# Dense blocks in couples of pairs, norm scaling on ScalarE, and one more bank in G1: a graph kernel on one core

## The chip, the core and the metric

The kernel runs on one NeuronCore of a Trainium2 chip. Each engine executes its own queue of instructions in program order: TensorE (PE; its weight loads are shown as PEld), VectorE (DVE), ScalarE (ACT), GpSimd (POOL) and SyncE (SP, which here issues DMAs). They meet at semaphores. The metric is the device time of one execution in microseconds (us), of which the median of several runs is taken.

## What is computed

Two graph networks over 50,000 nodes of 128 features and 12,500 edges, each followed by a residual sum and a layer norm:

```python
def _cheb_layer(h, src, dst, dinv, W, b):
    agg = segment_sum((h * dinv)[src], dst)
    return concatenate([h, -(agg * dinv)]) @ W + b
# L0: tanh(cheb) 128->256, three times tanh(cheb) 256->256 with W2, cheb 256->128
# L1: three times
    msg = relu(h[src] + edge_attr @ Wl[i] + bl[i])
    h = (h + segment_sum(msg, dst)) @ W[i] + b[i]
    h = where(h >= 0, h, 0.01 * h)
x = layernorm(x + L0(x));  x = layernorm(x + L1(x))
```

## The kernel before

**Two kinds of work.** Most nodes receive no edge. For them every layer is a dense product of their own row. This *dense* work runs over 98 blocks of 512 nodes, taken as 49 pairs `k`, each with blocks `q` = 0 and 1. The nodes that do receive edges are computed again in 25 *edge blocks* of 512 edge slots, layer by layer. Phases L1 to L5 are L0's five layers and G1 to G3 are L1's three. Each phase gathers its rows with indirect DMAs from GpSimd (L879), so it can begin only when the table of the phase before is stored.

**The dense work of the second network** is `gin(k, sub, q)`. In sub 0 PE turns the block (four transposes) and ACT copies it to `y_t[q]`. In subs 1 to 3 PE multiplies (L1013), ACT adds the bias (L1257), and DVE takes the leaky maximum (L1661). In sub 4 PE turns back and DVE adds the residual (L1666), into the tile that was loaded. Its bank is `mm[q][0]` (`gin_bank`). So a pair is ten slots, and two blocks are in flight.

**The norm** of a pair (`norm2`) is on DVE: `bn_stats` of eight tiles (L1587), 14 more short steps on 128x8 values, each behind a semaphore of the one before, and eight `tensor_scalar` of 128x128 that subtract the mean and scale (L1615). Then SP stores, and `out_done` adds one to `pairs_out`. The norm of edge rows in L5 and G3 (`norm_slots`) does its statistics on DVE too, but its scaling on ACT (L1381), which waits for `s_shift` (L1640).

**What sets the order.** `whole_plan` writes one list of pieces, and each engine runs its part of it in that order. Pairs 0 to 19 of `gin` lie inside the first network's dense work. Pairs 20 to 48 are 290 slots, of which 230 have the pieces of L5, G1, G2 and G3 spread among them (`spread`, with weights SLOTS where a phase is under way and GAP at its ends). The last 60 slots, six pairs, have nothing beside them: the *tail*. `with_norms` puts one step of a pair's norm, or three of the edge rows', behind each piece. When the next norm begins, or a load needs the buffer, what is left is put at once. At the end come 25 `scatter` pieces: GpSimd writes the edge rows into the output, four DMAs a block, and waits in each until enough pairs are stored (`pairs_out`), since those hold old values for the same nodes.

**In G1** an edge block needs its own rows too. PE turns them (`turn(pb, own[q])`) into bank `pb`, the bank into which `back` turns the rows that go out; ACT empties both.

## Times and profile before

| | us |
|---|---|
| median of 3 runs | 3108.41 (3106.94 to 3113.32) |
| the profiled execution, its own time | 3105.48 |
| its span in the trace | 3103.7 |
| busy in the span: PE, DVE, ACT, POOL | 2814.2, 1986.5, 1902.8, 1371.6 |

"Busy" counts an engine's instructions, not its waits. PEclk is the clock that TensorE was granted, as a share of 2.4 GHz; 0.5 is 1.2 GHz. "Idle before" is the time an engine stood still ahead of an instruction, with what released it. The stretches used below are L5 (2172 to 2357), G1 (2401 to 2584), G2 (2612 to 2752), G3 (2793 to 2972), with a gap between each two in which the next phase's rows are stored and gathered, and the tail (2990 to 3076).

### The profile page before, as it was taken

The page shows a single profiled execution, that of the slowest core. Times are in us where ns is not written, and L with a number is a line of the kernel's source. Part 1 is how long each engine was busy: PE and PEld are TensorE (multiplying, and loading weights), DVE is VectorE, ACT ScalarE, POOL GpSimd, SP SyncE. Part 2 cuts the span into 40 slices and gives each one's busy share as a digit, 9 for nine tenths or more (in the row PEclk, how much of TensorE's full clock was granted, in tenths as well). Part 3 has the DMA queues.
Part 4 walks back from the last instruction along what each step waited for, and adds up shares of the span by engine and source line. Part 5 has one row for each costly group of instructions (what it writes and reads, how often), then busy time and mean ns, then how long its engine had stood idle before and what let it go on. Part 6 is the DMA issues. An engine that isn't in the chain of part 4 may idle for free. (4 is left out here: it accounts for less than half of the span.)

```text
span 3103.7 us, 37813 instructions
## 1 busy us (share of the span) xinstructions
PE 2814.2 (91%) x11458; PEld 1837.7 (59%) x11458; DVE 1986.5 (64%) x5289; ACT 1902.8 (61%) x3226; POOL 1371.6 (44%) x1339
## 2 busy tenths in 40 slices
PE   8789999999999999999999998999886988987664
PEld 5556666666666655578767776777443554543321
DVE  4777666676666733266656664565787657777765
ACT  5456666666666677667766766776555666765542
POOL 0006777777770000144324423341653554756584
PEclk9899999999999999999999999999998999998877
DMA  2232222235452265456646664665774777974432
GB/s 71 73 92 58 75 53 59 69 87 165 144 157 73 62 208 198 165 190 209 216 151 215 205 197 162 207 214 187 238 232 135 229 233 210 310 236 141 131 103 75
DMA packets 462534, 483.52 MB, mean 156 GB/s; under 512 B 45564, under 2 KB 378641, under 8 KB 462330
## 3 DMA queue, kind: packets, MB, share of 16 engines
q1 hardware_dynamic: 414332, 388.95, 40.3%
q0 software_dynamic: 48000, 92.14, 10.6%
q8 instruction: 94, 1.54, 0.2%
q14 instruction: 108, 0.88, 0.1%
HBM read 251.34 MB, written 229.80 MB: 155 GB/s over the span
## 5 line engine op out<-in xcount | busy, mean ns | idle before, releaser
L879 POOL DMA_INDIRECT got<-h_tab,h_idx x400 | 414.0, 1035 | 997.8 <-DMA h_tab<-new_rows 525.5
L1240 ACT ACTIVATE h_t<-mm,b_s 128x512 f32<-128x512 f32 x784 | 494.8, 683 | 430.8 <-PE mm L1013 429.5
L1013 PE MATMUL mm<-h_t,w_s 128*128 128x512 f32 x1176 | 532.9, 594 | 1.1 <-ACT h_t L1240 1.1
L1653 DVE TENSOR_TENSOR low<-h_t,high 128x1024 fp32r<-128x1024 f32 x196 | 238.9, 1219 | 366.6 <-ACT high L1244 366.4
L1013 PEld LDWEIGHTS mm<-h_t,w_s 128*128 128x128 f32 x1176 | 216.8, 192 | 225.3 <-issue 220.1
L1013 PE MATMUL mm<-high,w_hi 128*128 128x512 f32 (+1 forms) x784 | 344.8, 440 | 0.0
L1013 PE MATMUL mm<-high,w_lo 128*128 128x512 f32 (+1 forms) x784 | 310.3, 396 | 0.0
L1661 DVE SCALAR_TENSOR_TENSOR y_t<-y_t 128x512 f32<-128x512 f32 x294 | 201.8, 686 | 153.0 <-ACT y_t L1257 151.4
L879 POOL DMA_INDIRECT got<-g_tab,g_idx x200 | 216.7, 1083 | 166.3 <-DMA g_tab<-new_rows 66.5
L1013 PE MATMUL mm<-y_t,wg_s 128*128 128x512 f32 (+1 forms) x348 | 199.5, 676 | 89.3 <-DVE y_t L1661 75.2
L1681 DVE TENSOR_TENSOR_SCAN agg<-keep,agg,pa 128x512 f32<-128x512 bf16 x125 | 159.7, 1278 | 145.4 <-PE pb L1003 144.7
L1013 PE MATMUL mm<-low,w_hi 128*128 128x512 f32 (+1 forms) x784 | 215.6, 397 | 9.8 <-DVE low L1653 9.8
L884 POOL DMA_INDIRECT node_tab<-scatter_val,scatter_idx x100 | 105.2, 1052 | 254.4 <-DVE src_idx L1527 224.2
L1289 ACT ACTIVATE scaled<-got,coef 128x256 f32<-128x256 f32 (+1 forms) x500 | 202.0, 484 | 16.6 <-DMA got<-h_tab,h_idx 16.6
L1244 ACT ACTIVATE high<-h_t 128x1024 fp32r<-128x1024 f32 x196 | 207.2, 1057 | 6.2
L1311 ACT ACTIVATE agg_hi<-agg 128x1024 fp32r<-128x1024 f32 x75 | 79.5, 1060 | 171.7 <-DVE agg L1681 171.7
L1013 PEld LDWEIGHTS mm<-low,w_hi 128*128 128x128 f32 x784 | 147.7, 189 | 47.7 <-DVE low L1653 12.2
L1013 PEld LDWEIGHTS mm<-high,w_hi 128*128 128x128 f32 x784 | 148.4, 189 | 45.3 <-issue 16.3
L1013 PEld LDWEIGHTS mm<-high,w_lo 128*128 128x128 f32 x784 | 148.3, 189 | 44.8 <-issue 16.3
L1257 ACT ACTIVATE y_t<-mm,bg_s 128x512 f32<-128x512 f32 (+1 forms) x174 | 117.4, 677 | 72.4 <-PE mm L1013 71.5
L1693 DVE TENSOR_TENSOR state_lo<-state,state_hi 128x1024 fp32r<-128x1024 f32 x75 | 91.8, 1225 | 105.0 <-ACT state_hi L1303 105.0
L1013 PEld LDWEIGHTS mm<-y_t,wg_s 128*128 128x128 f32 x348 | 62.7, 210 | 156.9 <-DVE y_t L1661 116.8
(231 smaller groups left out, 6414.8 us busy)
## 6 DMA issues: line engine op xcount, KB each, us to landing
state_x<-new SPq DMA_DIRECT2D x100, 512.0 KB, 5.1
h_tab<-new_rows SPq DMA_DIRECT2D x100, 512.0 KB, 6.0
state<-state_x SPq DMA_DIRECT2D x100, 512.0 KB, 4.3
g_tab<-new_rows SPq DMA_DIRECT2D x100, 256.0 KB, 4.2
x_t<-in_x_turned SPq DMA_DIRECT2D x97, 256.0 KB, 4.3
y_in<-y_tab SPq DMA_DIRECT2D x69, 256.0 KB, 4.3
...
```

The source lines that it names most:

```text
L879: pool.indirect_dma_start(out=to, out_offset=None, in_=table, in_offset=bass.IndirectOffsetOnAxis(ap=index, axis=0)).then_inc(done, 16)
L884: pool.indirect_dma_start(out=table, in_=of, in_offset=None, out_offset=bass.IndirectOffsetOnAxis(ap=index, axis=0)).then_inc(done, 16)
L1013: last = pe.matmul(to[:, 0:cols], w, m, start=begin and i == 0, stop=end and i == len(weights) - 1)
L1240: last = act.activation(h_t[q][:, i, 0:c], mm[q][i][:, 0:c], ACT.Tanh, bias=bias[:, i:i + 1])
L1244: last = act.activation(high[q][:, :, 0:c], h_t[q][:, :, 0:c], ACT.Copy)
L1257: act.activation(y_t[q][:, 0:c], bank[:, 0:c], ACT.Identity, bias=bg_s[:, sub - 1:sub]).then_inc(u_ready, 1)
L1289: last = act.activation(scaled[q][:, j, 0:width], got[q][:, j, 0:width], ACT.Copy, scale=coef[:, t:t + 1])
L1311: act.activation(agg_hi[q][:, :, :], agg[q][:, :, :], ACT.Copy).then_inc(agg_high, 1)
L1653: dve.tensor_tensor(out=low[q][:, :, 0:c], in0=h_t[q][:, :, 0:c], in1=high[q][:, :, 0:c].bitcast(f32), op=ALU.subtract).then_inc(h_low, 1)
L1661: dve.scalar_tensor_tensor(out=y_t[q][:, 0:c], in0=y_t[q][:, 0:c], scalar=SLOPE, in1=y_t[q][:, 0:c], op0=ALU.mult, op1=ALU.max).then_inc(g ...
L1681: last = dve.tensor_tensor_scan(agg[q][:, i, :], keep[:, SB * b:SB * (b + 1)], msg[q] if ph in GIN else bank[:, :], agg[1 - q][:, i, SB - ...
L1693: dve.tensor_tensor(out=state_lo[q][:, :, :], in0=state[q][:, :, :], in1=state_hi[q][:, :, :].bitcast(f32), op=ALU.subtract).then_inc(stat ...
```

## The change

- **Couples.** From pair `COUPLED` = 35 on, two pairs run together, as 20 slots: each sub takes four blocks, the second pair with `z_t` and banks `mm[q][1]`. One norm is made for both, on 128x16 values.
- **ScalarE scales.** For all pairs from 20 on DVE ends the norm with one step that makes `d_shift`, and ACT scales (`scale_out`, eight activations a pair). DVE, before it writes 1/std anew, waits for the scaling of the norm before.
- **G1's own turn** goes to a bank of its own, `ob` = `mm[0][1]`. ACT empties it, and the chain's bank, ahead of the message's relu.
- **Weights.** At the end of a phase (last two blocks) the pieces of L5, G1 and G2 weigh 0.1 of a slot and those of G3 0.4. L5, G1 and G2 are spread over pairs 20 to 34 (150 slots), G3 over the first 80 slots of the couples. The tail is again 60 slots, now three couples.

```diff
+COUPLED = PAIRS - 14
+DRAINED = {L1: 0.5, L2: 0.5, L3: 0.5, L4: 0.5, L5: 0.1, G1: 0.1, G2: 0.1, G3: 0.4}
+DRAIN = 2
...
+def couple_slot(k, at):
+    sub, at = divmod(at, 4)
+    out = [("gin", k + at // 2, sub, at % 2)]
+    if (sub, at) == (0, 0):
+        out.append(("norm2", k - 1 if k == COUPLED else k - 2))
+    if sub == 3 and at in (0, 2) and k + 2 < PAIRS:
+        out.append(("load_y", k + 2 + at // 2))
+    if (sub, at) == (4, 3) and k + 2 == PAIRS:
+        out.append(("norm2", k))
+    return out
...
-            steps[what] = [(what, k, i) for i in range(NORM_STEPS + 2)]
+            pairs = together(k) if what == "norm2" else [k]
+            scaled = what == "norm2" and k >= EARLY
+            steps[what] = [(what, k, i) for i in range(NORM_STEPS + (1 if scaled else 2))]
+            steps[what] += [("scale_out", p, q) for p in pairs for q in range(2)] if scaled else []
...
-                steps[what] += ([("out_done", k - 1)] if k else []) + [("store_out", k)]
+                steps[what] += [("out_done", p) for p in (together(k - 1) if k else [])]
+                steps[what] += [("store_out", p) for p in pairs]
...
-    slots = [(gin_slot(k, at), []) for k in range(EARLY, PAIRS) for at in range(10)]
-    plan += spread(sparse_parts((L5, *GIN)), slots[:-TAIL_SLOTS])
+    plan += spread(sparse_parts((L5, G1, G2)), [(gin_slot(k, at), []) for k in range(EARLY, COUPLED) for at in range(10)])
+    slots = [(couple_slot(k, at), []) for k in range(COUPLED, PAIRS, 2) for at in range(20)]
+    plan += spread(sparse_parts((G3,)), slots[:-TAIL_SLOTS])
...
-        gin_bank = lambda k, q: (pc, pd)[q] if k < EARLY else mm[q][0]
+        gin_bank = lambda k, q: (pc, pd)[q] if k < EARLY else mm[q][1 if second(k) else 0]
+        y_tile = lambda k, q: z_t[q] if second(k) else y_t[q]
...
-        cb = mm[1][1]
+        cb, ob = mm[1][1], mm[0][1]
...
-                        wait(pe, chain_rows_ready, b - 2)
-                        turn(pb, own[q], ST, SR)
...
+                        turn(ob, own[q], ST, SR)
...
+            def scale_out(k, q):
+                _, tiles, rows = dense_blocks(k)[q]
+                act.wait_ge(z2_scales, norm_number(k) - EARLY + 1)
+                tile = y_in[q][y_place(k)[0]]
+                for j in range(tiles):
+                    c = (2 * together(k).index(k) + q) * DT + j
+                    last = act.activation(tile[:rows, j, :], tile[:rows, j, :], ACT.Identity,
+                                          bias=d_shift[:rows, c:c + 1], scale=d_rstd[1][:rows, c:c + 1])
+                last.then_inc(ln2_done, 1)
...
+                if i == 4 and k >= EARLY:
+                    dve.wait_ge(ln2_done, 2 * k)
```

**PE in the middle of G1** (`scaled` holds the own rows, `w1_s` the chain's new ones, `pd` and `pb` the banks of the turn back). Before:

```order
L1008 MATMUL pd<-ident,new0 128x128 x4
L1008 MATMUL pb<-ident,w1_s 128x128 x4
L1013 MATMUL mm00<-y_t0,wg_s 128x512
L1003 MATMUL pb<-ident,scaled1 128x128 x4
L1003 MATMUL mm11<-ident,got1 128x128 x4
L1183 MATMUL pa<-state_hi1,state_lo0 128x512
L1185 MATMUL pa<-ident,got1 128x128 x4
```

and with the change:

```order
L1053 MATMUL pd<-ident,new0 128x128 x4
L1053 MATMUL pb<-ident,w1_s 128x128 x4
L1058 MATMUL mm10<-y_t1,wg_s 128x512
L1048 MATMUL mm01<-ident,scaled1 128x128 x4
L1048 MATMUL mm11<-ident,got1 128x128 x4
L1232 MATMUL pa<-state_hi1,state_lo0 128x512
L1234 MATMUL pa<-ident,got1 128x128 x4
```

The own turn stands at the same place behind the turn back, in `mm01` instead of `pb`.

**DVE in the tail**, from the sums that end a pair (or couple) to the next leaky maximum. Before, with the last seven short steps of one norm, its scaling, and the next statistics:

```order
L1666 TENSOR_TENSOR x_t10<-mm10,x_t10 128x512
L1575 SCALAR_TENSOR_TENSOR d_rstd1<-d_b1,d_rstd1 128x8
L1572 SCALAR_TENSOR_TENSOR d_a1<-d_rstd1 128x8
L1574 TENSOR_TENSOR d_b1<-d_a1,d_var1 128x8
L1575 SCALAR_TENSOR_TENSOR d_rstd1<-d_b1,d_rstd1 128x8
L1572 SCALAR_TENSOR_TENSOR d_a1<-d_rstd1 128x8
L1574 TENSOR_TENSOR d_b1<-d_a1,d_var1 128x8
L1575 SCALAR_TENSOR_TENSOR d_rstd1<-d_b1,d_rstd1 128x8
L1615 TENSOR_SCALAR y_in01<-y_in01,d_mean1,d_rstd1 128x128 x4
L1615 TENSOR_SCALAR y_in11<-y_in11,d_mean1,d_rstd1 128x128 x4
L1587 BN_STATS d_stats1<-x_t00 128x6 x4
L1587 BN_STATS d_stats1<-x_t10 128x6 x4
```

and with the change:

```order
L1745 TENSOR_TENSOR y_in01<-mm00,y_in01 128x512
L1745 TENSOR_TENSOR y_in11<-mm10,y_in11 128x512
L1745 TENSOR_TENSOR x_t00<-mm01,x_t00 128x512
L1745 TENSOR_TENSOR x_t10<-mm11,x_t10 128x512
L1649 BN_STATS d_stats1<-y_in01 128x6 x4
L1649 BN_STATS d_stats1<-y_in11 128x6 x4
L1649 BN_STATS d_stats1<-x_t00 128x6 x4
L1649 BN_STATS d_stats1<-x_t10 128x6 x4
L1652 TENSOR_TENSOR d_a1<-d_stats1 128x16
```

The scaling and the burst of short steps have gone from here; the statistics are of sixteen tiles.

**ACT in the tail**, with the change, around the first block's sub 3, to which the load of the next couple pulls all that is left of the norm:

```order
L1306 ACTIVATE z_t1<-mm11,bg_s 128x512
L1306 ACTIVATE y_t0<-mm00,bg_s 128x512
L1422 ACTIVATE x_t01<-x_t01,d_shift,d_rstd1 128x128 x4
L1422 ACTIVATE x_t11<-x_t11,d_shift,d_rstd1 128x128 x4
L1422 ACTIVATE y_in00<-y_in00,d_shift,d_rstd1 128x128 x4
L1422 ACTIVATE y_in10<-y_in10,d_shift,d_rstd1 128x128 x4
L1306 ACTIVATE y_t1<-mm10,bg_s 128x512
L1306 ACTIVATE z_t0<-mm01,bg_s 128x512
```

where there stood before only

```order
L1257 ACTIVATE y_t0<-mm00,bg_s 128x512
L1257 ACTIVATE y_t1<-mm10,bg_s 128x512
L1253 ACTIVATE y_t0<-mm00 128x512
L1253 ACTIVATE y_t1<-mm10 128x512
L1257 ACTIVATE y_t0<-mm00,bg_s 128x512
L1257 ACTIVATE y_t1<-mm10,bg_s 128x512
```

The sixteen scalings now stand between the first block's bias and the second's.

## Rows read from the trace of the kernel before

**Rows 1.** The page's busy times, and the granted clock in 40 slices.

```profile
PE 2814.2 (91%) x11458; PEld 1837.7 (59%) x11458; DVE 1986.5 (64%) x5289; ACT 1902.8 (61%) x3226; POOL 1371.6 (44%) x1339
...
PEclk9899999999999999999999999999998999998877
```

**Rows 2.** Stretches from L5 to the tail: busy us by engine, granted clock, DMA.

```profile
core 0: us, PE busy (x) PEld busy (x) DVE busy (x) ACT busy (x) POOL busy (x), PEclk, DMA share, GB/s
2172.00:2357.00 185.00, 152.41 (x579) 84.08 (x578) 149.68 (x459) 102.48 (x231) 95.97 (x100) 0.94 0.74 224
2401.00:2584.00 183.00, 164.66 (x744) 95.88 (x743) 108.41 (x247) 121.97 (x222) 88.36 (x83) 0.98 0.74 222
2612.00:2752.00 140.00, 139.32 (x573) 78.69 (x572) 109.10 (x258) 101.21 (x177) 100.65 (x88) 0.99 0.96 297
2752.00:2793.00 41.00, 32.28 (x120) 15.71 (x119) 33.67 (x106) 22.63 (x37) 23.87 (x24) 1.00 0.62 176
2793.00:2972.00 179.00, 130.04 (x419) 66.20 (x418) 129.92 (x429) 92.10 (x183) 109.38 (x110) 0.84 0.45 132
2990.00:3076.00 86.00, 56.84 (x158) 23.99 (x158) 61.33 (x230) 34.92 (x59) 57.11 (x66) 0.87 0.28 89
```

**Rows 3.** One cycle of the tail (start us, us, engine, instruction, idle before).

```profile
3034.07 0.69 DVE L1666 TENSOR_TENSOR y_in<-mm,y_in 128x512 f32<-128x512 f32 x1
...
3034.68 0.16 DVE L1575 SCALAR_TENSOR_TENSOR d_rstd<-d_b,d_rstd 128x8 f32<-128x8 f32 x1
...
3036.12 2.14 DVE L1615 TENSOR_SCALAR y_in<-y_in,d_mean,d_rstd 128x128 f32<-128x128 f32 x8
...
3038.18 1.64 DVE L1587 BATCH_NORM_STATS2 d_stats<-y_in 128x6 f32<-128x128 f32 x8
...
3039.73 0.68 DVE L1661 SCALAR_TENSOR_TENSOR y_t<-y_t 128x512 f32<-128x512 f32 x1
...
3040.46 1.98 PE L1013 MATMUL mm<-y_t,wg_s 128*128 128x512 f32 x4 [3.02 <-DVE y_t L1661]
...
3041.63 0.69 ACT L1257 ACTIVATE y_t<-mm,bg_s 128x512 f32<-128x512 f32 x1 [3.46 <-PE mm L1013]
```

**Rows 4.** Timeline of G3 around the norm of four edge blocks.

```profile
2850.76 6.26 ACT L1381 ACTIVATE last_rows<-last_rows,s_shift,d_rstd 128x128 f32<-128x128 f32 x16 [8.10 <-DVE s_shift L1640]
...
2874.71 3.19 DVE L1587 BATCH_NORM_STATS2 d_stats<-last_rows 128x6 f32<-128x128 f32 x16
...
2884.41 6.26 ACT L1381 ACTIVATE last_rows<-last_rows,s_shift,d_rstd 128x128 f32<-128x128 f32 x16 [7.35 <-DVE s_shift L1640]
...
2891.27 0.69 DVE L1661 SCALAR_TENSOR_TENSOR y_t<-y_t 128x512 f32<-128x512 f32 x1 [6.90 <-ACT y_t L1257]
```

**Rows 5.** Waits in the stretch of G3 (us in total, times, longest).

```profile
PE mm L1013 <- DVE y_t L1661: 32.7, 8, 7.7
```

**Rows 6.** Waits in the stretch of G1.

```profile
PE pb L1003 <- ACT new_rows L1362: 17.0, 22, 1.5
```

**Rows 7.** GpSimd's first gather of G2.

```profile
2596.22 1.27 POOL L879 DMA_INDIRECT got<-g_tab,g_idx  x1 [43.57 <-DMA g_tab<-new_rows]
```

**Rows 8.** Timeline of the end: last sum, last store, last scatters.

```profile
3075.57 0.55 DVE L1666 TENSOR_TENSOR y_in<-mm,y_in 112x384 f32<-112x384 f32 x1
...
3085.14 1.20 SPq L752 DMA_DIRECT2D out_x<-y_in  x2
...
3089.47 0.96 POOL L884 DMA_INDIRECT out_x<-last_rows,scatter_idx  x1 [2.26 <-SPq L759]
...
3093.26 0.96 POOL L884 DMA_INDIRECT out_x<-last_rows,scatter_idx  x1 [0.31 <-issue]
```

**Rows 9.** GpSimd: last gather, first scatter, end of the unbroken stream.

```profile
2934.66 0.94 POOL L879 DMA_INDIRECT got<-g_tab,g_idx  x1 [0.30 <-issue]
...
2936.18 1.00 POOL L884 DMA_INDIRECT out_x<-last_rows,scatter_idx  x1 [0.16 <-issue]
...
3060.39 0.96 POOL L884 DMA_INDIRECT out_x<-last_rows,scatter_idx  x1 [0.30 <-issue]
```

**Rows 10.** One form of scaling activation, from 2000 us on.

```profile
L1381 ACT ACTIVATE last_rows<-last_rows,s_shift,d_rstd 128x128 f32<-128x128 f32 x100 | 39.2, 479 | 51.0 <-DVE s_shift L1640 51.0
```

More of the change, by code:

```diff
@@ L101, in gin_slot @@
     out = [("gin", k, at // 2, at % 2)]
-    if at == 9 and k + 1 in (EARLY, PAIRS):
+    if at == 9 and k + 1 == EARLY:
         out.append(("norm2", k))
@@ L140, in sparse_parts @@
             inside = any(p[0] in ("in", "mm", "back") and p[2] in range(BLOCKS) for p in part)
-            yield [p for p in part if 0 <= p[2] < BLOCKS], (SLOTS if inside else GAP)[ph]
+            drain = any(p[0] == "back" and p[2] >= BLOCKS - DRAIN for p in part) or not any(
+                p[0] in ("in", "mm", "back") and p[2] < BLOCKS - DRAIN for p in part)
+            yield [p for p in part if 0 <= p[2] < BLOCKS], (GAP if not inside else DRAINED if drain else SLOTS)[ph]
 def spread(parts, slots):
@@ L592, in slot_rows, with linear_count, norm_number @@
             return table[base:base + EP, :].rearrange("(b j p) f -> b p j f", j=ST, p=SR)[b]
+        def linear_count(k, sub, q):
+            pairs = together(k)
+            return 6 * pairs[0] + 2 * len(pairs) * (sub - 1) + 2 * pairs.index(k) + q + 1
+        def norm_number(k):
+            return k if k < COUPLED else COUPLED + (k - COUPLED) // 2
         def split_layers(k):
@@ L1083, in gin @@
                 else:
-                    pe.wait_ge(g_ready, 6 * k + 2 * (sub - 2) + q + 1)
+                    pe.wait_ge(g_ready, linear_count(k, sub - 1, q))
                 if sub < 4:
-                    product(bank, [wg_s[:, sub - 1, :]], [y_t[q][:, 0:c]], c).then_inc(g_mm, 1)
+                    product(bank, [wg_s[:, sub - 1, :]], [y_tile(k, q)[:, 0:c]], c).then_inc(g_mm, 1)
                 else:
-                    turn_back(bank, y_t[q], tiles, rows).then_inc(z2_turned, 1)
+                    turn_back(bank, y_tile(k, q), tiles, rows).then_inc(z2_turned, 1)
             def mm_block(ph, b, i):
@@ L1262, in come_in @@
                 q = n % 2
[L1263 to L1267 removed]
+                if ph == L1:
                     act.wait_ge(turned, n + 1)
@@ L1272, in come_in @@
                     act.wait_ge(chain_turned, b + 1)
+                    wait(act, mm_done, 2 * (n - 1))
+                    act.activation(res[q][:, :], ob[:, :], ACT.Copy).then_inc(copied, 1)
                     wait(act, chain_mm, b - 1)
                     act.activation(chain_in[q], cb[:, :], ACT.Copy).then_inc(chain_copied, 1)
+                if ph in GIN:
+                    act.wait_ge(turned, n + 1)
+                    act.wait_ge(scanned, n - 1)
+                    act.activation(msg[q], pa[:, :], ACT.Relu).then_inc(msg_done, 1)
             def scale(ph, b):
@@ new lines, in norm1, with norm2 @@
+                scale_rows(0, *mine[i - NORM_STEPS], z_tile(k, i - NORM_STEPS), ln1_done)
+            def norm2(k, i):
+                mine = [(p, *block) for p in together(k) for block in dense_blocks(p)]
+                tiles = [y_in[q][y_place(p)[0]] for p, q, _, _ in mine]
+                if i == 0:
+                    for p, q, _, _ in mine:
+                        dve.wait_ge(z2_ready, 2 * p + q + 1)
+                if i == 4 and k >= EARLY:
+                    dve.wait_ge(ln2_done, 2 * k)
+                if i < NORM_STEPS:
+                    norm(1, norm_number(k), i, [block[1:] for block in mine], lambda q: tiles[q])
+                    return
+                dve.wait_ge(norm_link[1], NORM_STEPS * (norm_number(k) + 1))
+                if k >= EARLY:
+                    c = slice(0, len(mine) * DT)
+                    dve.scalar_tensor_tensor(out=d_shift[:, c], in0=d_mean[1][:, c], scalar=-1.0, in1=d_rstd[1][:, c],
+                                             op0=ALU.mult, op1=ALU.mult).then_inc(z2_scales, 1)
+                    return
+                scale_rows(1, *mine[i - NORM_STEPS][1:], tiles[i - NORM_STEPS], ln2_done)
```

63 lines of the change are left out of this document (33 added, 30 removed).

## The prediction

> **What bounds the kernel now.** I read the page first: PE is busy 91% of the span, and its clock stands at 0.8 or below in the last four of 40 slices [rows 1]. That the change begins at pair 20 means that nothing ahead of 2172 us moves, so I asked for busy times by stretch [rows 2]. The reader is to see three kinds of stretch there. In G2 PE is busy 139.3 of 140 us: only fewer PE instructions could shorten it. In G1 it is busy 164.7 of 183. In G3 (130 of 179) and in the tail (57 of 86) no engine is full, and the clock is down to 0.84 and 0.87. There a chain between engines sets the pace, and a timeline has to say which.
>
> In the tail one pair takes 13.8 us: the sum of one block at 3034.07, that of the block three pairs later at 3075.57 [rows 3, 8], 41.5 / 3. Inside the cycle DVE never rests between 3034.07 and 3040.4: sum, short steps, 2.14 us of scaling, 1.64 us of statistics, then the leaky maximum of sub 1. PE waited 3.02 us for that one, and ACT 3.46 for PE [rows 3]. So DVE's norm stands in the path of the tail.
>
> In G3 the period is 33.65 us for four edge blocks (2850.76 to 2884.41). ACT stands still for 7.35 us until DVE has `s_shift`, then scales for 6.26, and DVE waits 6.90 for what comes behind that [rows 4]. PE waits 32.7 us in all for leaky maxima there [rows 5]. These stalls come from the edge rows' norm, which the change leaves as it is.
>
> In G1 PE waits 22 times, 17.0 us in all, until ACT has emptied bank `pb` [rows 6]. That is nearly all of the 18.3 us in which PE isn't busy there.
>
> **The change, part by part.** The sum is made against the profiled execution: 3103.7 us of span, 3105.5 of its own time, which is 2.9 below the median of the runs.
>
> *G1's bank.* PE's 22 waits for `pb` go. ACT's order changes too (own copy, chain copy, relu), but it can begin as soon as the chain's rows are turned, while PE makes the message, so the relu should not come later. What is late next is ACT: busy 122 of 183 us [rows 2], and it gets eight scalings for each of four pairs. Bounds: all 17 us, or nothing if the wait is only handed to the next bank. I take 12, nearer the first, since ACT has a third of its time free.
>
> *Scaling on ACT.* DVE's eight operations took 2.14 us a pair [rows 3]. Sixteen of ACT's take 6.26 [rows 4], so eight take 3.1. In G2 PE is full, and DVE and ACT are at 109 and 101 of 140 us: nothing is gained. ACT there first waits for DVE's last step and then scales, some 1.5 + 3.1 us in which what is queued behind it (copies, biases) stands. Between a dense block's product and its next one lie two slots. Some 45 slots lie in the 140 us, so that is 6.2 us, against a round trip of 2.7 (product 1.0, bias 0.69, maximum 0.68, signals between them). So a pause of 3.5 us is covered and 1.1 may not be. I take 0, nearest to PE's full row; the bounds are 0 and +4 for four pairs. In L5 DVE is the fuller one (150 of 185): a gain of 2, bounds 0 and 5.
>
> *Gaps between phases and their weights.* The next phase's gathers start when the last rows have landed: GpSimd had waited 43.6 us for it before G2 [rows 7]. With the small weights a phase's last pieces come two to three slots earlier, and the gap before G3 is filled with couples. Some 1.4 us a slot, twice, less what those slots cost later (0.7): −3 in all. The cover is thin: in the gap pairs the ScalarE queue now holds 3.1 us of scaling between the copies of the two blocks. Bounds −8 and +4.
>
> *G3.* One couple falls on two groups of edge blocks. DVE loses per pair the 2.14 us of scaling and, because a couple has one norm, half of its 14 short steps of 0.20, 1.4. ACT gains 3.1. The two stalls of each group, 7.35 and 6.26 us, stay. Of the other 20 us DVE is on the path for some and ACT for others. If all of DVE's went: −3.5 a group; if the four blocks in flight also fill the hole of 6.90 in part: −5; if ACT's 3.1 lands on the path while DVE's does not: +1.5. I take −2, nearest to DVE, which is the busier one (130 to 92 us), and for five groups −10, with −25 and +8 as ends.
>
> *The tail.* One round with four blocks, counted from the end of the first block's bias in sub 3. DVE makes the leaky maximum (0.69) and the last five short steps (1.0): 1.7. The load of the next couple has pulled all sixteen scalings to this place: ACT 6.3, until 8.0. Then three biases at 0.72: 10.2. Then DVE's last maximum, four sums at 0.69 and sixteen statistics (3.2): 16.9. Then four maxima with a short step each, 3.6, for sub 1: 20.5. PE needs 1.1 and ACT 0.7 for the first block of sub 2, its maximum is covered by the row of four, and sub 3's first bias is ready some 2.6 us after it: 23.1. Two pairs took 27.7, so a couple gains 4.6. The last couple has no load behind it, so its scalings fall into sub 4, where ACT has nothing else: 20.5, a gain of 7.2. Together 4.6 + 4.6 + 7.2 = 16.4, taken as −16. Ends: −25 (sixteen scalings wholly covered, DVE's 18 us a couple as the pace) and −5 (the clock at 1.2 GHz after ACT's hole, which makes four products 3.4 us longer in each round).
>
> *The end.* The last sum ended at 3076.1, the last store was issued at 3085.14, the last scatter block began at 3089.47 and GpSimd was done at 3094.2 [rows 8]; the span ended 9.5 later. Now the last norm is of fifteen tiles: 1.5 us more of statistics, and 5.9 of ACT's scaling, one after the other, instead of 1.97 by DVE. That is +6. `out_done` of pair 47 now stands behind the store of pair 48, so two scatter blocks wait for the end instead of one. Block 23 takes 5.3 us from E+16 (E is the end of the last sum), and block 24 follows: +2 more. Sum +8, bounds +5 and +11.
>
> *The sum.* −2 (L5) −3 (gaps) −12 (G1) ±0 (G2) −10 (G3) −16 (tail) +8 (end) = −35. So the span is 3068.7, its execution 3070.5, and the median of runs 3073.4.
>
> **A rule against it.** The change gives ACT tiles of 128 columns, of which one takes 479 ns alone [rows 10] and 0.39 in a row, while one bias of 512 columns takes 0.69. The Trainium skill, page "VectorE: DVE Perf Modes", section "The TRN2 errata — SBUF-src ops pay a fixed extra latency per instruction", says that such operations pay a fixed time each, whatever their width, and that work should be cut into 512 elements or more. By it sixteen pieces are the wrong form for ScalarE. Its figure, 224 cycles plus the width at 1.2 GHz, gives an estimate of 293 ns a piece and 4.7 us for sixteen, and with that the tail would be 5 us shorter than in my sum. The trace agrees in kind and not in size: the measured 6.26 us decides, and the sum goes by it.
>
> **The rivals.**
> 1. *The scatters become the bound.* After the last gather (2935.6) GpSimd wrote 23 blocks without a break to 3061.4, 5.4 us a block [rows 9]. All 25 need 136 us, and then come 9.5: the end can't lie nearer to the last gather than 146 us. It is 168 now, and 168 − 16 + 8, with what G3 saves behind that gather, 157. If G3 and G1 give their larger ends (−25 and −17), the last gather is at some 2897 and the tail's −25 is cut off by the scatters: 2897 + 146 = 3043, or 3048 as a median. For it: PE, DVE and ACT all have room in G3. Against it: the two stalls are still there.
> 2. *ScalarE takes DVE's place.* In G3 and the tail the scaling stands in one piece in front of three biases; if the blocks in flight don't cover it, those two stretches keep their time, and only L5, gaps and G1 gain: −17 + 8, 3099. For it: a pause of 13.6 us by the same engine already rules G3. Against it: in the tail DVE is the one that is waited for.
> 3. *The bank in G1 only hands its wait on*, to the chain's bank or to ACT: G1 gives 0 and the rest stands, 3085. For it: PE's wait was for an engine, not for the bank alone.
> 4. *Slower.* ACT's wait for `z2_scales` and its scaling are exposed in the 15 pairs outside the couples, 1.5 + 3.1 us each, where no stall is now: 15 × 4.6 = +69, on −35: 3142. It decides from half of that on, 2.3 us a pair. For it: every engine runs in order, and ACT feeds both PE and DVE. Against it: the slots between a product and its successor.
>
> **How the numbers follow.** The forecast, a gain of 35 with its terms roughly as they are, has 0.52; its own range is 3060 to 3087. Rival 1 has 0.14, rival 2 0.14, rival 3 0.12, and rival 4 0.08, of which half only to the point where it eats the gain. Predicted 3073. The range from 3046 to 3100 leaves out rival 4 and the far ends of the others, some 0.15. A measurement of this kernel can tell about 0.2%, 6.2 us, from no change. Faster by more than that: forecast, rivals 1 and 3 and most of 2, 0.87. Within it: 0.06. Slower: 0.07.
>
> **What would show it.** G1: no wait of PE for `new_rows` on the own turn, and 25 blocks in some 171 us. G2 unchanged at 140. G3: the two stalls as before, a period of some 31.5. The tail: 23 us from couple to couple, an idle PE of some 4 to 5 us at ACT's sixteen scalings, and DVE no longer ahead of PE. The end: some 36 us from the last sum to the span's end instead of 28. It is wrong if PE waits in G2 for copies behind `scale_out` (rival 4), if G1 stays at 183 (3), if a couple takes 27 us (2), or if GpSimd has no break ahead of its last two blocks (1).

## The result, and the profile after

The changed kernel takes 3072.4 us in the median of 4 runs (3069.9 to 3076.4), the kernel before 3109.4 of 4 (3106.9 to 3113.3). The ratio is 0.988, with a 95% interval of 0.987 to 0.990. The profiled execution took 3071.0 us, its span 3069.2.

```profile
PE 2780.1 (91%) x11458; PEld 1843.9 (60%) x11458; DVE 1917.0 (62%) x4968; ACT 1981.7 (65%) x3457; POOL 1366.0 (45%) x1339
...
PEclk9899999999999999999999999999999999997777
```

PE's busy time fell from 2814.2 to 2780.1 us with the same 11458 products [rows 1]. That is the first thing to see: no product was taken out, and yet 34 us of busy time went. The clock of the last four slices is 0.7, where it was 0.8 and 0.7.

The stretches that answer to [rows 2], in the order L5, G1, G2, G3, tail:

```profile
2156.00:2341.00 185.00, 148.85 (x573) 83.28 (x572) 145.04 (x442) 107.31 (x244) 95.34 (x99) 0.96 0.73 224
2385.00:2548.00 163.00, 155.91 (x740) 95.34 (x739) 96.06 (x211) 133.50 (x259) 87.26 (x82) 1.00 0.82 246
2577.00:2727.00 150.00, 141.85 (x573) 79.34 (x572) 99.69 (x219) 114.52 (x217) 95.24 (x88) 0.97 0.91 277
2762.00:2953.00 191.00, 136.57 (x424) 70.47 (x423) 120.96 (x352) 111.44 (x235) 114.69 (x116) 0.79 0.46 132
2953.00:3036.00 83.00, 51.57 (x184) 29.66 (x182) 58.72 (x208) 52.04 (x106) 66.44 (x77) 0.81 0.31 101
```

In G1 PE is busy 156 of 163 us, where it was 165 of 183. G2's stretch has become 150 us with PE at 142, where PE was full in 140. In G3, in a stretch 12 us longer, ACT is busy 19 us more, and PE has a clock of 0.79 instead of 0.84.

For the stages I took fixed marks from the traces: the last residual sum of the first network, the starts of the 25 edge-attribute products of G1, G2 and G3, and the end of the last sum. This table carries the rest of the text (us; "first" runs to the last residual sum of the first network):

| | first | L5, gap | G1 | gap | G2 | gap | G3 | to last sum | end | span |
|---|---|---|---|---|---|---|---|---|---|---|
| before | 2165.3 | 228.6 | 183.2 | 30.6 | 135.6 | 29.9 | 189.6 | 113.3 | 27.6 | 3103.7 |
| after | 2149.1 | 229.2 | 162.8 | 31.7 | 145.7 | 23.8 | 201.4 | 92.2 | 33.2 | 3069.2 |
| e1, before +352 B | 2151.2 | 231.7 | 179.8 | 30.6 | 139.0 | 29.9 | 189.4 | 112.2 | 27.4 | 3091.2 |
| e3, after +32 B | 2162.4 | 231.7 | 162.8 | 32.5 | 145.7 | 24.4 | 200.9 | 90.9 | 33.3 | 3084.6 |
| e5, e1 + bank | 2152.1 | 230.9 | 155.9 | 30.5 | 136.6 | 30.8 | 191.3 | 112.3 | 27.5 | 3067.7 |
| e4, after without bank | 2151.2 | 231.8 | 195.7 | 33.0 | 143.1 | 23.9 | 201.4 | 91.9 | 33.2 | 3105.3 |
| e6, after, DVE scales | 2156.7 | 231.7 | 156.5 | 29.3 | 137.7 | 22.8 | 191.9 | 91.8 | 31.6 | 3049.9 |
| e7, after without couples | 2148.3 | 231.6 | 162.8 | 32.5 | 145.8 | 34.2 | 197.3 | 119.3 | 26.8 | 3098.5 |
| e8, after, attributes early | 2154.0 | 232.9 | 162.8 | 32.5 | 140.7 | 23.7 | 195.2 | 94.3 | 33.2 | 3069.4 |
| e9, after, old weights | 2155.3 | 232.4 | 161.7 | 33.8 | 139.6 | 27.5 | 198.4 | 95.2 | 33.2 | 3077.0 |
| e11, e6 + spread norm | 2147.5 | 230.3 | 156.6 | 28.5 | 136.9 | 22.8 | 174.1 | 95.9 | 31.7 | 3024.3 |

Three columns of the first two lines were in no term of the prediction or had another sign: the first network is 16 us shorter, G2 is 10 longer and G3 12 longer.

**G1.** The wait of PE for `new_rows` [rows 6] isn't in the list any more. The longest waits of DVE and ACT in the stretch are now

```profile
DVE agg L1760 <- ACT scaled L1325: 44.7, 23, 4.8
...
ACT new L1387 <- PE pc L1058: 22.3, 19, 1.6
```

The first of them was there before, too (46.7 us).

**G3.** Waits of PE and ACT in its stretch:

```profile
PE pa L1232 <- ACT state_hi L1436: 41.8, 10, 7.2
ACT last_rows L1442 <- DVE s_shift L1718: 30.4, 5, 8.7
```

The wait of [rows 5], PE's for a leaky maximum, isn't in the list any more. PE waits 41.8 us for `state_hi` instead: the ACT copy of the edge attributes, which in ACT's queue stands behind one of two scalings, the couple's (L1422) or the edge rows' (L1442). ACT's timeline in this stretch shows the first:

```profile
2825.80 6.26 ACT L1442 ACTIVATE last_rows<-last_rows,s_shift,d_rstd 128x128 f32<-128x128 f32 x16 [8.74 <-DVE s_shift L1718]
...
2844.22 1.65 ACT L1422 ACTIVATE y_in<-y_in,d_shift,d_rstd 128x128 f32<-128x128 f32 x4 [0.84 <-DVE d_shift L1692]
2845.77 0.66 ACT L1306 ACTIVATE y_t<-mm,bg_s 128x512 f32<-128x512 f32 x1
2846.34 1.63 ACT L1422 ACTIVATE y_in<-y_in,d_shift,d_rstd 128x128 f32<-128x128 f32 x4
2847.88 0.57 ACT L1325 ACTIVATE scaled<-pa 128x512 f32<-128x512 f32 x1
2848.36 1.63 ACT L1422 ACTIVATE x_t<-x_t,d_shift,d_rstd 128x128 f32<-128x128 f32 x4
...
2850.46 1.64 ACT L1422 ACTIVATE x_t<-x_t,d_shift,d_rstd 128x128 f32<-128x128 f32 x4
...
2852.57 0.61 ACT L1436 ACTIVATE state_hi<-new 9x512 fp32r<-9x512 f32 x1
```

and this is the second, at the next group of edge blocks, on all engines:

```profile
2864.31 6.26 ACT L1442 ACTIVATE last_rows<-last_rows,s_shift,d_rstd 128x128 f32<-128x128 f32 x16 [3.14 <-DVE s_shift L1718]
...
2871.17 0.69 DVE L1740 SCALAR_TENSOR_TENSOR y_t<-y_t 128x512 f32<-128x512 f32 x1 [6.90 <-ACT y_t L1306]
...
2872.09 0.61 ACT L1436 ACTIVATE state_hi<-new 9x512 fp32r<-9x512 f32 x1
...
2872.75 0.79 PE L1232 MATMUL pa<-state_hi,state_lo 9*128 9x512 f32 x1 [6.35 <-ACT state_hi L1436]
```

The 6.26 us of edge scaling and the 6.90 us in which DVE stands are those of [rows 4]. From 2791.99 to 2935.32 ACT begins such a scaling every 35.8 us on the mean, where it was 34.3 before. The four distances are 33.8, 38.5, 34.0 and 37.0 us: the two long ones are those in which the four pieces of 1.6 us for the couple stand.

**G2** has a wait that wasn't there:

```profile
PE pa L1232 <- ACT state_hi L1436: 7.4, 5, 3.2
```

**The tail**, which answers to [rows 3], from one couple's sums to the next and the last:

```profile
2993.18 1.28 DVE L1745 TENSOR_TENSOR x_t<-mm,x_t 128x512 f32<-128x512 f32 x2
...
3008.57 0.17 DVE L1692 SCALAR_TENSOR_TENSOR d_shift<-d_mean,d_rstd 128x16 f32<-128x16 f32 x1
...
3008.78 3.18 ACT L1422 ACTIVATE x_t<-x_t,d_shift,d_rstd 128x128 f32<-128x128 f32 x8 [1.72 <-DVE d_shift L1692]
...
3011.87 3.17 ACT L1422 ACTIVATE y_in<-y_in,d_shift,d_rstd 128x128 f32<-128x128 f32 x8
...
3014.95 0.67 ACT L1306 ACTIVATE y_t<-mm,bg_s 128x512 f32<-128x512 f32 x1
...
3016.39 1.12 PE L1053 MATMUL mm<-ident,y_t 128*128 128x128 f32 x4 [7.05 <-DVE y_t L1740]
...
3017.46 1.28 DVE L1745 TENSOR_TENSOR y_in<-mm,y_in 128x512 f32<-128x512 f32 x2
...
3033.53 0.69 DVE L1745 TENSOR_TENSOR x_t<-mm,x_t 128x512 f32<-128x512 f32 x1
```

DVE has `d_shift` ready at 3008.7, then sixteen scalings of ACT go until 3015.0, and PE stands 7.0 us. From couple to couple 24.3 us, and 16.1 to the last.

**The end**, which answers to [rows 8]:

```profile
3034.81 1.15 DVE L1745 TENSOR_TENSOR y_in<-mm,y_in 128x512 f32<-128x512 f32 x2
...
3043.14 3.18 ACT L1422 ACTIVATE x_t<-x_t,d_shift,d_rstd 128x128 f32<-128x128 f32 x8 [2.54 <-DVE d_shift L1692]
...
3047.89 1.50 SPq L797 DMA_DIRECT2D out_x<-y_in  x2
3049.54 0.18 POOL L1020 TENSOR_TENSOR carrier<-carrier 1x1 f32<-1x1 f32 x1 [9.28 <-SPq L804]
...
3058.74 0.96 POOL L929 DMA_INDIRECT out_x<-last_rows,scatter_idx  x1 [0.31 <-issue]
```

GpSimd stands 9.28 us ahead of the last two scatter blocks, and the span ends 33.2 us behind the last sum.

### The profile page after: what moved, and what is told of

It reads as the page before. It is cut to its first block and busy times, and to the rows that moved or that the text cites. A ratio compares the mean times of both kernels' runs of the same rounds, so it can differ in the third digit from the quotient of the medians.

```text
span 3069.2 us, 37703 instructions
## 1 busy us (share of the span) xinstructions
PE 2780.1 (91%) x11458; PEld 1843.9 (60%) x11458; DVE 1917.0 (62%) x4968; ACT 1981.7 (65%) x3457; POOL 1366.0 (45%) x1339
## 5 line engine op out<-in xcount | busy, mean ns | idle before, releaser
L1740 DVE SCALAR_TENSOR_TENSOR y_t<-y_t 128x512 f32<-128x512 f32 x252 | 173.5, 688 | 160.3 <-ACT y_t L1306 158.6
L1760 DVE TENSOR_TENSOR_SCAN agg<-keep,agg,pa 128x512 f32<-128x512 bf16 x125 | 159.7, 1277 | 137.8 <-PE pb L1048 137.7
L1058 PE MATMUL mm<-y_t,wg_s 128*128 128x512 f32 x264 | 145.6, 651 | 30.3 <-DVE y_t L1740 15.6
L1772 DVE TENSOR_TENSOR state_lo<-state,state_hi 128x1024 fp32r<-128x1024 f32 x75 | 91.8, 1225 | 103.0 <-ACT state_hi L1354 103.0
L1760 DVE TENSOR_TENSOR_SCAN agg<-keep,agg,scaled 128x512 f32<-128x512 bf16 x75 | 96.2, 1282 | 86.6 <-ACT scaled L1325 85.9
L924 POOL DMA_INDIRECT got<-y_tab,y_idx x100 | 105.2, 1052 | 91.4 <-DMA y_tab<-new_rows 36.9
```

The costliest lines, as they stand in the source:

```text
L924: pool.indirect_dma_start(out=to, out_offset=None, in_=table, in_offset=bass.IndirectOffsetOnAxis(ap=index, axis=0)).then_inc(done, 16)
L1058: last = pe.matmul(to[:, 0:cols], w, m, start=begin and i == 0, stop=end and i == len(weights) - 1)
L1740: dve.scalar_tensor_tensor(out=tile, in0=tile, scalar=SLOPE, in1=tile, op0=ALU.mult, op1=ALU.max).then_inc(g_ready, 1)
L1760: last = dve.tensor_tensor_scan(agg[q][:, i, :], keep[:, SB * b:SB * (b + 1)], msg[q] if ph in GIN else bank[:, :], agg[1 - q][:, i, SB - ...
L1772: dve.tensor_tensor(out=state_lo[q][:, :, :], in0=state[q][:, :, :], in1=state_hi[q][:, :, :].bitcast(f32), op=ALU.subtract).then_inc(stat ...
```

## The experiments

Each is the kernel before or the changed one with one edit; e5 and e11 add one to the kernel of another run. Times are medians; the ratio is to the kernel before, timed on the same chip (3109 to 3112 us).

### Where the first 16 us came from

The two plans are the same for the first network. What differs there is memory: the change makes six of the norm's small tiles twice as wide (one of 192 bytes and five of 32), and with that every SBUF tile allocated after them lies 352 bytes further on. `high`, an operand of the first network's fp32r products, began at byte 195232 of each partition, which is 32 past a multiple of 64, and now begins at 195584, a multiple of 1024. So I shifted the tiles and changed nothing else.

```diff
         d_b = [sb(f"d_b{v}", [P, w]) for v, w in enumerate(widths)]
+        gap = sb("gap", [P, 88])
```

The number is 88 in e1, 8 in e2 and e3, 120 in e10 and 64 in e12, of four bytes each.

e1 is the kernel before with 352 bytes:

> The kernel before with 352 unused bytes a partition ahead of `got0`, so that this tile and all behind it stand at the addresses that they have with the change (a multiple of 64 bytes; before, 32 past one). Nothing else differs. In the changed kernel's trace the last sum of the first network came 16.2 us earlier than before, although its instructions up to there are the same. Theory A (the addresses do it): that stretch falls from 2165 to 2149 us and the whole by about 16, to 3093. Theory B (another execution, another chip): 2165 and 3109, no change.

Measured 3093.1, ratio 0.994 (0.993 to 0.996): an unused tile makes the kernel before 18 us faster, and PE's busy time falls from 2814.2 to 2793.9. e2, with 32 bytes:

> The same with 32 unused bytes: the tiles stand at multiples of 64 bytes, but not of 128. Theory A with a step of 64 bytes: 3093 as with 352 bytes. Theory A with a step of 128 or more: about 3109. Theory B: 3109.

Measured 3107.6, 0.999 (0.998 to 1.000): 3 us by the medians, at the edge of what can be told. e3, the changed kernel with 32 bytes:

> The changed kernel with 32 unused bytes at the same place, so that its tiles stand 32 past a multiple of 64 again. Theory A: the stretch up to the first network's last sum goes from 2149 back to 2165, the whole from 3072 to about 3088. Theory B: 3072.

Measured 3086.0, 0.992 (0.991 to 0.994): the changed kernel loses 14 us. e10, before with 480 bytes:

> The kernel before with an unused tile of 480 bytes a partition behind the norm's tiles, so that all tiles behind it begin at a multiple of 128 bytes, though not at one of 256 or more. Before they begin 32 bytes past a multiple of 64. The shift by 352 bytes (to a multiple of 1024) was worth 17.6 us, the one by 32 bytes (to a multiple of 64, half-way between two of 128) 3.1. Theory: the fp32r products read their operands in pieces of 128 bytes at most, so this shift is worth as much as the one by 352: 3092 to 3095. Rival: the pieces are longer (256 bytes or more), and it is worth as little as the 32 bytes: 3106 to 3109. Third case: nothing about the pieces but the distance to one certain tile decides; then some value between the two.

Measured 3105.7, 0.9985 (0.997 to 0.9995), 6 us under the kernel before on the same chip: a third of e1's gain, and nearest to the rival. e12, the changed kernel with 256:

> The changed kernel with an unused tile of 256 bytes a partition behind the norm's tiles, so that all tiles behind it begin at a multiple of 256 bytes that is not one of 512, where in the changed kernel they begin at a multiple of 1024. In the kernel before, a begin at a multiple of 128 that is not one of 256 left the products at nearly their old length. Theory: a multiple of 256 is what the fp32r products want; then nothing changes: first network 2149 to 2152 us, the product of high and w_lo 391 to 392 ns on the mean, and a median within 3 us of 3072.4. Rival: they want 512 or more; then the first network takes 2156 to 2162 us, that product 394 ns, and the median lies at 3078 to 3086.

Measured 3075.2, 0.988 (0.987 to 0.990), the same as the changed kernel: the theory's case.

The groups of instructions by line and form, from 1300 to 2140 us, show which instructions it is. Before:

```profile
L1013 PE MATMUL mm<-high,w_lo 128*128 128x512 f32 x168 | 66.5, 396 | 0.0
```

and in e1:

```profile
L1014 PE MATMUL mm<-high,w_lo 128*128 128x512 f32 x168 | 65.7, 391 | 0.0
```

| `high` begins at a multiple of | kernels | first network, us | `mm<-high,w_lo`, ns |
|---|---|---|---|
| 32 | before, e3 | 2165.3, 2162.4 | 396, 394 |
| 64 | e2 | 2165.0 | 394 |
| 128 | e10 | 2159.9 | 394 |
| 256 | e12 | 2152.5 | 391 |
| 1024 | e1, after | 2151.2, 2149.1 | 391, 392 |

The other fp32r products of this stretch shorten in the same way (`pc<-agg_lo,w_hi` from 401 to 398 ns). The plain fp32 products of `h_t` (597 and 596 ns) and the work of ACT and DVE keep their lengths. So the addresses are worth about 18 us to the kernel before (e1) and 12 to 14 to the changed one (e3), and the largest step lies between 128 and 256 bytes. Ten kernels with the tiles at a multiple of 256 have a first network of 2147.5 to 2156.7 us, 2151.8 on the mean. Against the 2164.2 of before, e2 and e3 that is 12.4, so some of the 16.2 between the two profiled executions is chance. All tiles move together in these kernels. Which of them counts, and by what mechanism, stays open.

### The bank in G1

e4 is the changed kernel with the own turn in `pb` again, and ACT's order as before:

```diff
+                        wait(pe, chain_rows_ready, b - 2)
+                        turn(pb, own[q], ST, SR)
...
-                        turn(ob, own[q], ST, SR)
...
+                if ph in (L1, G1):
+                    act.wait_ge(turned, n + 1)
+                    wait(act, mm_done, 2 * (n - 1))
+                    act.activation(res[q][:, :], pb[:, :], ACT.Copy).then_inc(copied, 1)
```

> The changed kernel with G1's own rows turned into bank pb again, with the waits and the order of ScalarE's copies of before. The bank theory (PE's 22 waits for pb, 17.0 us, were G1's loss): from the first to the last edge block of G1 183 us instead of 162.8, the whole 3092. Rival (G1 gained because scaling left DVE, or from the addresses): G1 stays below 170 us, the whole below 3080.

Measured 3108.1, 0.9993 (0.998 to 1.000), with G1 at 195.7 us: more than the theory's 3092 and 183. The wait is back, and longer than in [rows 6]; I read that as ACT's scaling, which stands in the same queue now:

```profile
PE pb L1048 <- ACT new_rows L1412: 27.5, 22, 2.7
```

e5 is e1 with the bank `ob` and ACT's new order alone.

```diff
-        cb = mm[1][1]
+        cb, ob = mm[1][1], mm[0][1]
...
-                        wait(pe, chain_rows_ready, b - 2)
-                        turn(pb, own[q], ST, SR)
...
+                        turn(ob, own[q], ST, SR)
...
+                    act.activation(res[q][:, :], ob[:, :], ACT.Copy).then_inc(copied, 1)
```

> The kernel before with the 352 unused bytes of e1 and of the change only this: G1's own rows go to a bank of their own, and ScalarE copies them and the chain's rows ahead of the relu. It is to be compared with e1 (3093, G1 179.8 us from its first to its last edge block). Theory A (the bank saves PE's own waits for pb, 17.0 us, wherever it is built in): G1 163, the whole 3076. Theory B (in e4 the bank was worth 33 us because scaling on ScalarE makes the waits for pb longer; alone it is worth less than 17, since another wait stands behind it): G1 168 or more, the whole 3081 or more.

Measured 3068.7, 0.986 (0.984 to 0.988). G1 goes from 179.8 (e1) to 155.9:

```profile
2383.00:2539.00 156.00, 154.20 (x744) 95.95 (x743) 107.03 (x249) 120.77 (x220) 95.87 (x88) 1.00 0.84 252
```

PE is full, and G1 gains more than theory A had (163). The bank and the shifted addresses together, without couples, weights or ScalarE's scaling, are as fast as the whole change. The gain of 23.9 is more than the 17.0 us of waiting. In e1 PE was idle 19.2 us of 180 and busy 160.9; in e5 idle 1.8 and busy 154.2. So 17.3 came from idle time and 6.6 from busy time, with the same number of products and the clock at 1.00 in both: 0.3 us for each of the 22 stops. The products' own lengths add up to 272.1 us in e1 and 270.2 in e5, so at most 1.9 of the 6.6 are longer products. The rest is overlap: where PE stops, neighbouring products overlap less, and the same work covers more of the time. The ends of products are modelled in these traces, so this split is rough. Both e4 and e5 move the turn and the order of ACT's copies together. What the order is worth alone isn't shown.

### ScalarE's scaling

e6 is the changed kernel, couples kept, where DVE scales again by `tensor_scalar`:

```diff
+SCALED_FROM = PAIRS + 9
...
-            scaled = what == "norm2" and k >= EARLY
-            steps[what] = [(what, k, i) for i in range(NORM_STEPS + (1 if scaled else 2))]
+            scaled = what == "norm2" and k >= SCALED_FROM
+            steps[what] = [(what, k, i) for i in range(NORM_STEPS + (1 if scaled else 2 * len(pairs)))]
...
-                scale_rows(1, *mine[i - NORM_STEPS][1:], tiles[i - NORM_STEPS], ln2_done)
+                scale_rows(1, i - NORM_STEPS, *mine[i - NORM_STEPS][2:], tiles[i - NORM_STEPS], ln2_done)
```

> The changed kernel with the norm's scaling on VectorE for all pairs again, couples and all else kept. Theory A (in G2 and G3 the scaling stands in ScalarE's queue ahead of the attribute copies for which PE then waits, 7.4 and 41.8 us; it costs there what it gives in the tail): G2 from 145.7 to about 138, G3 from 201 to 190 or less, the stretch to the last sum from 92 to about 100, the end from 33 to 29, the whole 3055 to 3065. Theory B (VectorE is what bounds G3 and the tail, and the move of the scaling is the gain): G3 over 205, the tail over 105, the whole 3085 or more.

Measured 3050.3, 0.980 (0.978 to 0.981). G1, G2 and G3 of it:

```profile
2395.00:2552.00 157.00, 156.58 (x748) 96.95 (x747) 107.55 (x248) 120.52 (x220) 88.42 (x82) 1.00 0.86 260
2582.00:2720.00 138.00, 135.71 (x561) 76.45 (x560) 106.51 (x248) 99.30 (x174) 98.56 (x86) 1.00 0.96 300
2743.00:2935.00 192.00, 142.81 (x467) 73.33 (x466) 140.68 (x427) 100.37 (x198) 122.13 (x121) 0.84 0.48 141
```

That is under the 3055 to 3065 of theory A, which had ACT's scaling as a gain of 8 us in the tail. G1 gets shorter by 6.3, G2 by 8.0, G3 by 9.5, the two gaps by 3.4, the end by 1.6. The tail stays (91.8), and L5 with its gap is 2.5 longer, which the other kernels' 228.6 to 232.9 don't tell from chance. The medians differ by 22 us, the stages from L5 on by 27, since this profiled execution had a first network 7.6 us longer, in which nothing differs. In G1 PE is full again. In G3 the wait for the attribute copy shrinks, but most of it stays:

```profile
PE pa L1233 <- ACT state_hi L1437: 26.5, 8, 6.7
PE pc L1059 <- DVE new L1790: 22.5, 8, 5.4
```

These are 49.0 us where the changed kernel has 41.8 and 11.8 for the same two. So the wait for `state_hi` isn't the work of the dense norm's scaling alone. In e7 (below), with that scaling on ACT and no couples, it is about 5 us. It comes with the couples, stands behind the edge rows' scaling too, and grows by 15 us with ACT's scaling.

e8 asks whether it is the place of one copy. It puts the attribute copy one step earlier in ACT's queue:

```diff
-        yield [("in", ph, s), ("gather", ph, s + 4), ("load", ph, s + 2), ("load_res", ph, s - 1)]
-        yield [("mm", ph, s - 1, 0), ("new", ph, s - 1, 0), ("attr", ph, s + 1), ("load_late", ph, s + 1),
+        yield [("attr", ph, s + 1), ("in", ph, s), ("gather", ph, s + 4), ("load", ph, s + 2), ("load_res", ph, s - 1)]
+        yield [("mm", ph, s - 1, 0), ("new", ph, s - 1, 0), ("load_late", ph, s + 1),
```

> The changed kernel with the copy of the edge attributes one piece earlier: before the relu of the block ahead of it, and so before the scalings that stand behind that piece. Theory A (PE's new waits for this copy, 41.8 us in G3 and 7.4 in G2, are the loss there): G3 from 201 to about 185, G2 from 145.7 to 140, the whole about 3052. Theory B (the copy is only the first of several things that stand behind ScalarE's burst; relu and bias are next): the waits for it go and others of nearly their size come, G3 over 196, the whole 3067 or more.

Measured 3072.3, 0.9875 (0.986 to 0.989): no change, as theory B had it (G3, at 195.2, is just under its 196). G2 and G3 are 5 and 6 us shorter, which this execution lost elsewhere (4.9 in the first network, 3.7 in L5 with its gap, 2.1 in the tail). In G3 the wait for the attribute copy is gone, and PE waits for two others instead, 52.7 us in all:

```profile
PE pc L1058 <- DVE new L1789: 27.9, 10, 5.9
PE pa L1232 <- ACT scaled L1325: 24.8, 7, 6.2
```

So it isn't one badly placed copy. ACT's queue, with pauses of 3 to 6 us in it, hands most of such a pause here to whoever comes next.

### The couples

e7 keeps ScalarE's scaling, the bank and the weights, and drops the couples; G3 is spread over the same last 14 pairs, and the tail is six pairs again.

```diff
-COUPLED = PAIRS - 14
+COUPLED = PAIRS
+G3_FROM = PAIRS - 14
...
-    slots = [(couple_slot(k, at), []) for k in range(COUPLED, PAIRS, 2) for at in range(20)]
+    slots = [(gin_slot(k, at), []) for k in range(G3_FROM, PAIRS) for at in range(10)]
```

> The changed kernel without couples: all pairs one after the other, two blocks in flight, one norm a pair, scaling on ScalarE; G3 over the same eighty slots. Theory A (couples are the gain of the tail, 14.7 us a pair there as in the reckoning of a pair's cycle with ScalarE's scaling between its two copies): to the last sum 92 becomes 110 or more, G3 stays near 200, the end 27, the whole about 3085. Theory B (ScalarE's scaling is the gain, couples add little): to the last sum below 100, the whole below 3075.

Measured 3100.9, 0.997 (0.996 to 0.998). So the couples are worth 28.5 us, more than the 13 of theory A (3085): the stretch to the last sum takes 119.3 us where it had 110 or more, and the gap ahead of G3 wasn't in it. The 27.1 to the last sum and the 10.4 of the gap ahead of G3 are their gain, and 4.1 in G3 and 6.4 at the end are their price. Without them PE waits for the leaky maximum again, as in [rows 5]:

```profile
PE mm L1059 <- DVE y_t L1741: 32.2, 9, 6.5
```

Four kernels make a square of it (e5 has the old weights, which e9, below, shows to be worth nothing that can be told): DVE scaling in pairs 3068.7 (e5), DVE in couples 3050.3 (e6), ACT in pairs 3100.9 (e7), ACT in couples 3072.4 (after). ScalarE's scaling costs 32 us with two blocks in flight and 22 with four. The couples gain 18 with DVE scaling and 28 with ACT, which fits that they cover a part of the pause that ACT's scaling makes.

### The weights

e9 is the changed kernel where the last two blocks of a phase weigh as much as the others.

```diff
-DRAINED = {L1: 0.5, L2: 0.5, L3: 0.5, L4: 0.5, L5: 0.1, G1: 0.1, G2: 0.1, G3: 0.4}
+DRAINED = SLOTS
```

> The changed kernel with one edit: the last two blocks of a phase weigh as much as the others again (0.4 and 0.1 of a slot become the full weight). Theory of the prediction: the small weights bring a phase's last pieces two to three slots earlier and were worth 3 us in the gaps, so that without them the gap ahead of G2 and the gap ahead of G3 grow by 1 to 3 us each while the phases themselves lose as much or more in length, and the median goes from 3072.4 to 3073 to 3078. Rival: what the gaps gain is paid back inside the phases, because the last pieces are then denser, and the median stays within 3 us. Second rival: the 9.5 us that G3 lost with ScalarE's scaling and the -6 us of the gap ahead of G3 are one and the same shift of pieces; then G3 gets shorter and its gap longer by the same amount and the sum of the two stays at 225 us.

Measured 3073.2, 0.987 (0.985 to 0.989): nothing that can be told. The gaps grow by 2.1 and 3.7 us, as the theory had it, and G2 and G3 shrink by 6.1 and 3.0. The first rival holds: what the gaps gain is paid in the phases.

### A faster kernel

e11 is e6 with one more edit. The norm of four edge blocks is no longer flushed as a burst when an edge block's rows come up, but goes out two short steps behind each piece, and the scaling of one edge block behind each.

```diff
     def begin(what, at):
+        if what == "norm_slots" and not (at[0] in NORMED and ((at[1] + 1) % GROUP[at[0]] == 0 or at[1] + 1 == BLOCKS)):
+            return
         put(what, None)
...
-            put("norm_slots", 3)
+            put("norm_slots", (1 if steps["norm_slots"][0][0] == "scale_rows" else 2) if steps["norm_slots"] and steps["norm_slots"][0][1] == G3 else 3)
```

> The changed kernel with the scaling of the dense norms on VectorE (as in the fastest one so far, 3050.3) and one more edit: the norm of four edge blocks is no longer pushed out as one burst whenever an edge block's rows are ready, but put out two short steps behind each piece, and the ScalarE scaling of one edge block (four activations) behind each piece. Theory: in G3 the stalls of ScalarE for s_shift (7.4 to 8.1 us a group, 40 us in all) and the 6.26 us of sixteen scalings in one piece hold up the copies behind them; spread out, the first shrinks to under 3 us a group and the second to four pieces of 1.6, of which each is covered: G3 goes from 191.9 to 170 to 182 us and the whole to 3030 to 3042. L5, whose groups are of two blocks and only stop being flushed early, changes by less than 3 us. Rival: the chain of one edge block's steps (gather, message, scan, product, turn back) sets the 33.6 us a group, and the stalls only fill its holes: G3 stays above 188 and the whole at 3046 to 3051.

Measured 3027.7 (3022.2 to 3031.0), 0.973 (0.971 to 0.975), a little under the theory's range and 23 us under e6. G3 takes 174.1 us instead of 191.9, and the rest of the difference isn't told from chance. ACT's timeline in the middle of it, which answers to [rows 4]:

```profile
2801.65 1.65 ACT L1445 ACTIVATE last_rows<-last_rows,s_shift,d_rstd 128x128 f32<-128x128 f32 x4 [0.31 <-DVE s_shift L1721]
...
2804.29 3.17 ACT L1445 ACTIVATE last_rows<-last_rows,s_shift,d_rstd 128x128 f32<-128x128 f32 x8
...
2807.85 1.63 ACT L1445 ACTIVATE last_rows<-last_rows,s_shift,d_rstd 128x128 f32<-128x128 f32 x4
...
2832.56 1.65 ACT L1445 ACTIVATE last_rows<-last_rows,s_shift,d_rstd 128x128 f32<-128x128 f32 x4 [1.89 <-DVE s_shift L1721]
```

The stall ahead of `s_shift` is 0.3 and 1.9 us where it was 6.9 to 8.7 in e6, and the scaling is in pieces with biases and copies between. A part of the stall was handed on: in the stretch of G3 ACT waits 55.7 us for the product `pc`, where it was 32.9 in e6. How much of the 17.8 us is the stall and how much the smaller pieces, one edit for both can't tell. From 2771.43 to 2896.47 a group takes 31.3 us, where e6 took 34.2 (2781.46 to 2918.08, four groups).

## Why the prediction was right and where it was wrong

The predicted time was 3073 and the measured one 3072.4, but the terms don't agree with the stages. That the sum came out is luck: 16 us from the addresses and 13.5 more than forecast in G1 and the tail stand against 32 that G2 and G3 took beyond it.

| term | predicted | measured in the two traces | by the runs |
|---|---|---|---|
| addresses, first network | 0, not seen | −16.2 | −12 to −18 for the whole kernel (e1, e3) |
| L5 and both gaps | −5 | −4.4 (+0.6, +1.1, −6.1) | weights ±0 in all (e9) |
| G1 | −12 | −20.4 | bank −24, scaling on ACT +6 (e1, e5, e6) |
| G2 | 0 | +10.1 | scaling on ACT +8 (e6) |
| G3 | −10 | +11.8 | scaling on ACT +9.5 (e6) |
| tail | −16 | −21.1 | couples (e7) |
| end | +8 | +5.6 | fifteen tiles, one block more |
| sum | −35 | −34.6 | |

- **"Nothing ahead of 2172 us moves"** was the first step that failed. It is true of the plan and wrong of the time. With the addresses spoiled the change gives 25 us (e3: 3086), inside the range but well short of the forecast.
- **G1.** The mechanism was right (e4 and e5 switch it on and off), its size was not. "Bounds: all 17 us" was no bound: a stop cost 0.3 us more than its wait here. And rival 3 is refuted, since e5 gains 24 us by the bank and the order of ACT's copies. What PE still waits for in G1, 6.1 us for the chain's rows in `z_t`, goes with ACT's scaling (e6).
- **G2, "a pause of 3.5 us is covered".** This step failed. I worked out the cover for a dense block (two slots) and not for the edge blocks, whose attribute copy and message stand in the same queue. The wait that shows it is `PE pa <- ACT state_hi`. Of the 10 us, e6 gives back 8. That is the mechanism of rival 4. Its size in the 15 pairs outside the couples is 14 us (L5 to G2, after against e6), 0.9 a pair instead of 4.6. The small weights may hold another part, since G2 is 139.6 in e9.
- **G3, "nearest to DVE, which is the busier one".** The sign was wrong. Taking work from DVE gained nothing (given back, G3 is 9.5 us shorter in e6), and the period went to 35.8 us instead of 31.5. The end of +8 was passed too, with +11.8, of which the 9.5 that e6 gives back are ACT's scaling. The rest isn't told apart; a part of it is work that only moved, since 59 slots of dense work lie within G3 now and 55 before, and the gap ahead is 6.1 shorter. "The two stalls stay" was right in the main; the one for `s_shift` went from 38.2 to 30.4 us in all. The busy times said "DVE 130, ACT 92"; the timeline said that the two wait for each other in turn, ACT for `s_shift` and then DVE behind ACT's scaling [rows 4], so that ACT's part is as much on the path as DVE's. I had both.
- **The tail.** The couple's round was 24.3 us for 23.1 (PE's hole 7.0 instead of 4 to 5), and the last one 16.1 for 20.5. In the last couple ACT's scaling is out of the round altogether, and PE is busy 7.00 of 7.00 us from 3026 to 3033, with a block every 0.86 us. Three subs of four such blocks are 10.3 us, and the sums, statistics and turns ahead of them 5.8. I had summed ACT's and DVE's work one after the other where they overlap. In the whole stage DVE's scaling in e6 gives the same 91.8: there ScalarE's scaling is neither a gain nor a loss. Without couples it costs 7.0 us in that stage (119.3 in e7, 112.3 in e5). So the gain of the tail is the four blocks in flight (e6 against e5), not DVE's norm made shorter.
- **The end** went as described, with one scatter block more behind the last store. Its size was 33.2 instead of 36: the block began at E+13.9 and not E+16, since from the issue of the last store to GpSimd's next step it took 1.7 us instead of 4.3 [rows 8].
- **The rule of 512 elements or more.** The Trainium skill, page "VectorE: DVE Perf Modes", section "The TRN2 errata — SBUF-src ops pay a fixed extra latency per instruction", speaks for tiles of 512 elements or more, and so against pieces of 128 columns. The trace agrees: four such pieces take 1.63 us of ACT, one bias of 512 columns 0.67. The sixteen of the tail took 6.3 us (3008.78 to 3015.04), and PE stood 7.0 behind them. What the prediction did not draw from it was the consequence in the edge phases, where the same 1.6 us for four pieces stands between four copies.
- **Rival 2** ("ScalarE takes DVE's place"), as a mechanism, holds in G3 and, by e6, in G1 and G2, but not in the tail. Rival 1 did not come up: GpSimd has a break of 9.28 us ahead of its last two blocks.

One chain of kernels, each with one part more (e1, e5, e6, after), gives in medians −17.6 −24.4 −18.4 +22.1; the step from e5 to e6 holds the weights as well. A part's worth depends on the others: undone in the changed kernel, the bank is worth 36 us (e4) and not 24, and the couples 28 and not 18. I read it as bank, couples and scaling all leaning on ACT's time.
